# A transformer block with a scan and a mixture of experts: scan and post joined by channel, the residual add moved into the FFN2 loop, a fourth weight slot

**Trace summary.** The page is one execution under the profiler, slowest core; times in us unless marked ns, Lnnn a source line. Parts: engine busy times, 40 slices in busy tenths (PEclk is TensorE's granted clock), DMA queues, the critical chain, the costliest instruction groups (busy, mean ns, idle before and its releaser), DMA issues.

```text
span 6380.3 us, 56322 instructions; the slowest of 8 cores (6352.4 to 6380.3 us)
## 1 busy us (share of the span) xinstructions
PE 4248.5 (67%) x17824; PEld 1784.1 (28%) x17824; DVE 2051.6 (32%) x2999; ACT 1038.3 (16%) x1559; POOL 301.3 (5%) x263
## 2 busy tenths in 40 slices
PE   1343344444466995789578966897679776986797
PEld 0111111111122332333233422342233332332343
DVE  4202211121224332433333332433153415332333
ACT  1111111111122112201221121111211122112111
POOL 0000000000000100000000100000001000000000
PEclk8576676766778997899789977998889888997899
DMA  2353455555422332333233313332323222332242
GB/s 54 106 198 138 158 196 182 193 186 184 165 88 97 126 130 75 108 115 127 73 113 109 137 58 125 112 132 79 115 101 129 99 99 100 125 125 79 100 145 106
DMA packets 187230, 779.77 MB, mean 122 GB/s; under 512 B 29633, under 2 KB 29761, under 8 KB 113218
## 3 DMA queue, kind: packets, MB, share of 16 engines
q1 hardware_dynamic: 177986, 776.06, 34.2%
q10 hardware_dynamic: 8960, 0.10, 0.1%
HBM read 692.20 MB, written 83.89 MB: 122 GB/s over the span
## 4 chain that ended last, share of the span: by engine, by line
PE 64%; DVE 16%; DMA 10%; ACT 4%; issue 4%; DVEq 1%; SPq 1%; ACTq 0%
PE PB L713 28%; PE PB L750 15%; PE PB L572 8%; PE PB L605 7%; DMA RING<-scr_gu 2%; DMA RING<-scr_w 2%; DVE ZS L427 2%; DMA scr_gu<-RING 2%; DVE PB L407 2%; ACT BFIN L381 2%; PE PB L386 2%; DVE ZS L433 1%; PE PB L543 1%; DMA RING<-scr_dp 1%; PE PB L458 1%
## 5 line engine op out<-in xcount | busy, mean ns | idle before, releaser
L713 PE MATMUL PB<-BFIN,RING 128*128 128x512 bf16 x8192 | 1884.4, 394 | 505.2 <-DMA RING<-scr_gu 435.4
L713 PEld LDWEIGHTS PB<-BFIN,RING 128*128 128x128 bf16 x8192 | 818.5, 101 | 1558.1 <-issue 671.1
L750 PE MATMUL PB<-PRD,RING 128*128 128x512 bf16 x4096 | 977.2, 403 | 321.5 <-DVE PRD L732 118.9
L572 PE MATMUL PB<-BFIN,RING 128*128 128x512 bf16 x2048 | 512.9, 413 | 492.1 <-DMA RING<-scr_w 346.3
L726 DVE TENSOR_TENSOR UPE<-PB,CBE 128x512 f32<-128x512 f32 x512 | 354.2, 692 | 1246.2 <-PE PB L713 1241.2
L750 PEld LDWEIGHTS PB<-PRD,RING 128*128 128x128 bf16 x4096 | 415.7, 103 | 883.0 <-issue 463.8
L756 DVE TENSOR_TENSOR ACC<-PB,ACC 128x512 f32<-128x512 f32 x512 | 354.2, 692 | 857.8 <-PE PB L750 855.0
L732 POOL TENSOR_TENSOR PRD<-SG,UPE 128x512 bf16<-128x512 bf16 x256 | 297.1, 1160 | 5937.1 <-DVE UPE L726 5883.0
L605 PE MATMUL PB<-G,RING 128*128 128x512 bf16 x2048 | 469.1, 388 | 71.8 <-DMA RING<-scr_w 36.2
L720 ACT ACTIVATE SG<-PB 128x512 bf16<-128x512 f32 x512 | 304.0, 597 | 1215.1 <-PE PB L713 1202.5
L572 PEld LDWEIGHTS PB<-BFIN,RING 128*128 128x128 bf16 x2048 | 211.5, 104 | 793.5 <-issue 590.7
(11 more groups left out here) (104 smaller groups left out, 1715.0 us busy)
## 6 DMA issues: line engine op xcount, KB each, us to landing
RING<-scr_gu SPq DMA_DIRECT2D x256, 1024.0 KB, 5.1
RING<-scr_w SPq DMA_DIRECT2D x128, 1024.0 KB, 5.7
RING<-scr_dp SPq DMA_DIRECT2D x128, 1024.0 KB, 5.8
RING<-guT SPq DMA_DIRECT2D x256, 256.0 KB, 6.6
scr_gu<-RING SPq DMA_DIRECT2D x32, 1024.0 KB, 3.9
RING<-dpT SPq DMA_DIRECT2D x128, 256.0 KB, 6.2
X<-xT SPq DMA_DIRECT2D x64, 256.0 KB, 5.2
RING<-w1T SPq DMA_DIRECT2D x64, 256.0 KB, 6.2
```

The lines of the kernel that those rows point to most:

```text
L572: mmm = opi("tensor", "T", lambda E, k=k, fc4=fc4, b=b, slot=slot: E.matmul(PB[b][:], slot[:, k * 512 + fc4 * 128: k * 512 + (fc4 + 1) * 1 ...
L713: mmm = opi("tensor", "T", lambda E, k=k, fc4=fc4, b=b, slot=slot, BFIN=BFIN: E.matmul(PB[b][:], slot[:, k * 512 + fc4 * 128: k * 512 + (f ...
L750: mmm = opi("tensor", "T", lambda E, k=k, oc4=oc4, b=b, slot=slot: E.matmul(PB[b][:], slot[:, k * 512 + oc4 * 128: k * 512 + (oc4 + 1) * 1 ...
```

**Starting point.**

| what | before |
|---|---|
| time, median of 3 runs (lowest to highest) | 6729.86 us (6454.34 to 7022.51) |
| the profiled execution's own time | 6381.9 us |
| its span (slowest core) | 6380.3 us |
| mean granted TensorE clock, this core | 0.829 |
| busy: PE / DVE / ACT / POOL | 4248.5 / 2051.6 / 1038.3 / 301.3 us |
| chain that ended last: PE / DVE / DMA / ACT | 64% / 16% / 10% / 4% |
| cast of half a slab: DVE / ACT, mean | 1227 / 1906 ns |
| write of a slab / its load, issue to landing | 3.9 / 5.1 us (scr_gu) |

**Reference program.**

```python
h = ln(x) @ W_to.T                        # 512 columns: 256 real, 256 imaginary
# per token: s = s*decay + 0.1*u, rotated by omega, clipped to [-10, 10]
x2 = x + 0.1 * (scan(h) @ W_from.T)
h = gelu(ln(x2) @ W_ffn1.T + b1) @ W_ffn2.T + b2      # 4096 hidden
x3 = x2 + 0.1 * h
y = layernorm(x + x3)
# mixture of 8 experts, top 2; every expert is computed for every token
for e in range(8):
    gate, up = split(y @ gate_up[e].T)    # 1024 each
    acc += combine[e][:, None] * ((silu(gate) * up) @ down[e].T)
out = layernorm(y + acc)
```

**Modification.** The scan step and the two post steps become two steps, each with the two scans and the post of one channel; the buffers YR and YI of the scan shrink to one channel, and the chain has 13 steps instead of 14, with `chain_plan` as it was. The ring gets a fourth slot. The add of x (before the post norm) stands behind each x3 in FFN2's loop instead of in a loop of its own behind FFN2.

```diff
-        YR = sb("YR", [128, 2 * T]);  YI = sb("YI", [128, 2 * T])
+        YR = sb("YR", [128, T]);  YI = sb("YI", [128, T])
-        RING = sb("RING", [128, 3 * 4096], BF16)
+        RING = sb("RING", [128, 4 * 4096], BF16)
-        NRS = 3
+        NRS = 4
...
-            def s_scan():
-                for ch in range(2):
-                    opi("vector", "V", lambda E, ch=ch: E.tensor_tensor_scan(out=xc(YR, ch), data0=xc(DFU, ch), data1=xc(VR, ch), initial=STR[:, ch:ch + 1], op0=OP.mult, op1=OP.add))
-                    opi("vector", "V", lambda E, ch=ch: E.tensor_tensor_scan(out=xc(YI, ch), data0=xc(DFU, ch), data1=xc(VI, ch), initial=STI[:, ch:ch + 1], op0=OP.mult, op1=OP.add))
-            steps.append(s_scan)
-
-            def s_post(ch):
+            def s_sp(ch):
+                opi("vector", "V", lambda E, ch=ch: E.tensor_tensor_scan(out=YR[:, 0:T], data0=xc(DFU, ch), data1=xc(VR, ch), initial=STR[:, ch:ch + 1], op0=OP.mult, op1=OP.add))
+                opi("vector", "V", lambda E, ch=ch: E.tensor_tensor_scan(out=YI[:, 0:T], data0=xc(DFU, ch), data1=xc(VI, ch), initial=STI[:, ch:ch + 1], op0=OP.mult, op1=OP.add))
...
-            steps.append(lambda: s_post(0))
-            steps.append(lambda: s_post(1))
+            steps.append(lambda: s_sp(0))
+            steps.append(lambda: s_sp(1))
...
-        def emit_ffn2(i, g_ms):
+        def emit_ffn2(i, g_ms, u_ms):
...
                     bank_free[b] = x3_ms[oc]
+                    u_ms[oc] = opi("vector", "V", lambda E, oc=oc: E.tensor_tensor(
+                        out=xc(X2, oc), in0=xc(X0, oc), in1=xc(X2, oc), op=OP.add))
...
-            x3_ms = emit_ffn2(i, g_ms)
             u_ms = [None] * KC
-            for k in range(KC):
-                w("vector", x3_ms[k])
-                u_ms[k] = opi("vector", "V", lambda E, k=k: E.tensor_tensor(out=xc(X2, k), in0=xc(X0, k), in1=xc(X2, k), op=OP.add))
+            x3_ms = emit_ffn2(i, g_ms, u_ms)
```

More of the change, by code:

```diff
@@ L107, in build @@
         sems = {}
-        for name in ("SX", "R0", "R1", "R2", "SR", "SO", "T", "V", "S", "G"):
+        for name in ("SX", "R0", "R1", "R2", "R3", "SR", "SO", "T", "V", "S", "G"):
             sems[name] = es.enter_context(nc.semaphore("sem_" + name))
-        STEP = {"SX": 16, "R0": 16, "R1": 16, "R2": 16, "SR": 16, "SO": 16,
+        STEP = {"SX": 16, "R0": 16, "R1": 16, "R2": 16, "R3": 16, "SR": 16, "SO": 16,
                 "T": 1, "V": 1, "S": 1, "G": 1}
@@ L467, in prep @@
                 opi("vector", "V", lambda E, ch=ch: E.tensor_tensor(out=xc(VR, ch), in0=ZS[:, 0:T], in1=cfc(ch, 0, T), op=OP.mult))
-                opi("vector", "V", lambda E, ch=ch: E.tensor_tensor(out=xc(YR, ch), in0=PB[7][:], in1=sfc(ch, 0, T), op=OP.mult))
-                opi("vector", "V", lambda E, ch=ch: E.tensor_tensor(out=xc(VR, ch), in0=xc(VR, ch), in1=xc(YR, ch), op=OP.add))
+                opi("vector", "V", lambda E, ch=ch: E.tensor_tensor(out=YR[:, 0:T], in0=PB[7][:], in1=sfc(ch, 0, T), op=OP.mult))
+                opi("vector", "V", lambda E, ch=ch: E.tensor_tensor(out=xc(VR, ch), in0=xc(VR, ch), in1=YR[:, 0:T], op=OP.add))
                 opi("vector", "V", lambda E, ch=ch: E.tensor_tensor(out=xc(VI, ch), in0=PB[7][:], in1=cfc(ch, 0, T), op=OP.mult))
-                opi("vector", "V", lambda E, ch=ch: E.tensor_tensor(out=xc(YI, ch), in0=ZS[:, 0:T], in1=sfc(ch, 0, T), op=OP.mult))
-                return opi("vector", "V", lambda E, ch=ch: E.tensor_tensor(out=xc(VI, ch), in0=xc(VI, ch), in1=xc(YI, ch), op=OP.subtract))
+                opi("vector", "V", lambda E, ch=ch: E.tensor_tensor(out=YI[:, 0:T], in0=ZS[:, 0:T], in1=sfc(ch, 0, T), op=OP.mult))
+                return opi("vector", "V", lambda E, ch=ch: E.tensor_tensor(out=xc(VI, ch), in0=xc(VI, ch), in1=YI[:, 0:T], op=OP.subtract))
             steps = []
@@ L513, in make_chain @@
             steps.append(s_prep1)
-            def s_scan():
-                for ch in range(2):
-                    opi("vector", "V", lambda E, ch=ch: E.tensor_tensor_scan(out=xc(YR, ch), data0=xc(DFU, ch), data1=xc(VR, ch), initial=STR[:, ch:ch + 1], op0=OP.mult, op1=OP.add))
-                    opi("vector", "V", lambda E, ch=ch: E.tensor_tensor_scan(out=xc(YI, ch), data0=xc(DFU, ch), data1=xc(VI, ch), initial=STI[:, ch:ch + 1], op0=OP.mult, op1=OP.add))
-            steps.append(s_scan)
-            def s_post(ch):
-                opi("vector", "V", lambda E, ch=ch: E.tensor_tensor(out=xc(VR, ch), in0=xc(YR, ch), in1=cfc(ch, 1, T + 1), op=OP.mult))
-                opi("vector", "V", lambda E, ch=ch: E.tensor_tensor(out=xc(VI, ch), in0=xc(YI, ch), in1=sfc(ch, 1, T + 1), op=OP.mult))
+            def s_sp(ch):
+                opi("vector", "V", lambda E, ch=ch: E.tensor_tensor_scan(out=YR[:, 0:T], data0=xc(DFU, ch), data1=xc(VR, ch), initial=STR[:, ch:ch + 1], op0=OP.mult, op1=OP.add))
+                opi("vector", "V", lambda E, ch=ch: E.tensor_tensor_scan(out=YI[:, 0:T], data0=xc(DFU, ch), data1=xc(VI, ch), initial=STI[:, ch:ch + 1], op0=OP.mult, op1=OP.add))
+                opi("vector", "V", lambda E, ch=ch: E.tensor_tensor(out=xc(VR, ch), in0=YR[:, 0:T], in1=cfc(ch, 1, T + 1), op=OP.mult))
+                opi("vector", "V", lambda E, ch=ch: E.tensor_tensor(out=xc(VI, ch), in0=YI[:, 0:T], in1=sfc(ch, 1, T + 1), op=OP.mult))
                 opi("vector", "V", lambda E, ch=ch: E.tensor_tensor(out=xc(VR, ch), in0=xc(VR, ch), in1=xc(VI, ch), op=OP.subtract))
@@ L526, in s_post @@
                 opi("vector", "V", lambda E, ch=ch: E.tensor_scalar(out=STR[:, ch:ch + 1], in0=VR[:, ch * T + T - 1: ch * T + T], scalar1=10.0, scalar2=-10.0, op0=OP.min, op1=OP.max))
-                opi("vector", "V", lambda E, ch=ch: E.tensor_tensor(out=xc(VI, ch), in0=xc(YI, ch), in1=cfc(ch, 1, T + 1), op=OP.mult))
-                opi("vector", "V", lambda E, ch=ch: E.tensor_tensor(out=xc(YR, ch), in0=xc(YR, ch), in1=sfc(ch, 1, T + 1), op=OP.mult))
-                opi("vector", "V", lambda E, ch=ch: E.tensor_tensor(out=xc(VI, ch), in0=xc(VI, ch), in1=xc(YR, ch), op=OP.add))
+                opi("vector", "V", lambda E, ch=ch: E.tensor_tensor(out=xc(VI, ch), in0=YI[:, 0:T], in1=cfc(ch, 1, T + 1), op=OP.mult))
+                opi("vector", "V", lambda E, ch=ch: E.tensor_tensor(out=YR[:, 0:T], in0=YR[:, 0:T], in1=sfc(ch, 1, T + 1), op=OP.mult))
+                opi("vector", "V", lambda E, ch=ch: E.tensor_tensor(out=xc(VI, ch), in0=xc(VI, ch), in1=YR[:, 0:T], op=OP.add))
                 opi("vector", "V", lambda E, ch=ch: E.tensor_scalar(out=xc(ZB, 2 + ch), in0=xc(VI, ch), scalar1=10.0, scalar2=-10.0, op0=OP.min, op1=OP.max))
```

**Estimate beforehand.** Savings counted only where TensorE, 64% of the last-ending chain, stands still: 48 + 65 + 36 = 149 us of 6,382, giving 6,235 undisturbed or about 6,305 from the lowest timed 6,454; stated 6,300 us, range 6,180 to 6,640.

**Outcome.** New time over old: 0.9707, so faster.

| what | before | after |
|---|---|---|
| time, median (lowest to highest) | 6719.77 us (6377.8 to 7041.9, 10 runs) | 6665.69 us (6210.71 to 6880.78, 9 runs) |
| ratio of undisturbed runs | 1 | 0.9707, 95% interval 0.9625 to 0.9788 |
| median undisturbed core of the profiled execution | 6373.3 us (8 cores) | 6205.0 us (4 cores) |
| mean granted clock of these cores | 0.829 to 0.830 | 0.836 |

What follows compares the result with a forecast made beforehand.

Steps and rivals of the forecast that it cites:

- Scan chain: TensorE's wait for the second post step, 7.3 us a tile, ends one expert earlier; with slower matmuls 65 us over seven tiles.
- The slower matmuls behind a wait: W_from matmuls and the 128 behind the post-step wait run slower, 29.51 instead of 27.75 us; counted within 10 us a tile.
- Fused adds: After FFN2, seven of eight residual adds run while TensorE fills banks: about 6.0 us in each of 8 tiles, 48 us.
- Fourth slot, FFN2 of tile 0: Six waits for FFN2's weight slabs, 71.9 us in all, lose cast and write, about half: 36 us.
- Fourth slot, start-up: Start-up, before the first FFN1 matmul: the prediction gave no saving there.
- The strongest way to the other side: Denser stream lowers the granted clock from 0.829 to 0.77; matmuls grow 325 us, about 6,560 us; slower by over 2%: 0.05.

**Why the change came out faster, and where the prediction was right and wrong.**

Three savings add up, and the largest, the main cause, is the order of one step: undisturbed cores went from 6373.3 to 6205.0 us, 168 us. VectorE's last post step, for which the W_from matmuls wait, used to follow expert 6 directly in front of them; with 13 steps instead of 14 under an unchanged plan it follows expert 5 and runs under expert 6's matmuls. That order alone, set in the old kernel by one number of the plan and without any joining, took 62 us off; with the joined steps kept and only the order put back, the changed kernel lost 104 us, since then the second channel's scans stand in the wait as well (10.0 us a tile instead of 7.3). The adds of x put back behind FFN2 cost 54 us, and the fourth slot taken away 39 us. 62 + 54 + 39 = 155 of 168 us; the other 13 us were not taken apart, though experts 6 and 7 lost 68.0 us on core 7 with the whole change and 58.5 with the order alone.

**Scan chain: right in mechanism and in size, wrong in where it counts.** Forecast were 10 us in each of seven tiles, put down as 65 us (seven times 10 is 70): 7.3 us of waiting and the matmuls slowed behind it. On core 7 experts 6 and 7 of six tiles lost 68.0 us, 11.3 a tile. Tile 0, which was counted as a seventh, gave little there: 2.8 us on this core, and 2 to 5 us on the eight cores with the order alone. Probably that is because TensorE waits there for each of these experts' slabs to be cast, written and loaded all the same (11 to 20 us each).

**The slower matmuls behind a wait: right.** Before, TensorE stood still for 7.3 us behind expert 6, and then four W_from matmuls took 1.88 us, 0.47 us each, against 0.26 us (1.04 us for four) without the stop: the granted clock was 0.60 in the stretch with the stop, a mix of the levels 1.2 and 2.4 GHz (0.50 under the last W_from matmuls), against 1.00 after the change. So the wait cost some 4 us more than its own length in each tile (11.3 less 7.3). The Trainium skill, in TensorE: Matmul & The Clock Gate, the part on the HAM clock gate, says "the default state is throttled, and activity releases the throttle"; the trace agrees here: the clock was 0.50 under the last W_from matmuls behind the wait and 1.00 under most of the 128 that follow, and these 128 took 29.51 us, without the wait 27.75 us.

**Fused adds: right.** Forecast were 48 us, 6.0 a tile, from running seven of the eight adds while TensorE still fills banks; the FFN2 and post norm stretch of tiles 1 to 7 lost 5.9 us a tile, and putting the adds back cost 45.8 us in these stretches of all eight tiles and 54 us on the median core.

**Fourth slot, FFN2 of tile 0: right in mechanism, too large.** The forecast was that of six waits of 12 us, cast and write, about half, would go: 36 us. The six waits fell from 71.9 to 44.4 us, 27.5 us, and with three slots the stretch took 22.3 us more again. The casts and the write did move under the matmuls, but the next slab's f32 read, cast and write then set the pace: the read is issued only behind the load of the slab before, and from one slab's matmuls to the next one's it is, for instance, 18.0 us, and TensorE still waits 5.9 to 8.5 us a slab. That the experts' slabs would keep their waits held: 435.4 us before, 440.3 after. That no slot would help the later tiles held too: their longest wait for a slab, 190.3 us over six tiles before, was 184.3 us after and 188.4 us with three slots.

**Fourth slot, start-up: left out of the sum.** With three slots a weight read in start-up took a slot that VectorE freed only after it had built the tables, and ScalarE's casts for the first layer norm stood behind that read. FFN1 began 13.7 us earlier with the change, and with three slots 9.8 us of that went again. This omission and the slot's overestimate in FFN2 nearly cancel, so that the sum's closeness is in part luck.

**The sum and the range: the step that failed is the starting time.** The sum was 149 us, 2.3% of 6,382, and so faster by over 2%; the ratio is 0.9707, 2.9%, with an interval of 2.1 to 3.8%. For an undisturbed run the text had 6,235 us, and such runs took 6,211 to 6,225. But the stated time and its range, 6,300 us and 6,180 to 6,640, took the savings off the lowest timed run of before, 6,454 us, as if the median would be a run like that. It was not an undisturbed run (those took 6,378 to 6,398 us), and it lies 266 us below the median of the ten times before, 6,720 us. That median went to 6,666 us, only 54 us down: five of the nine times after, 6,666 to 6,881 us, have a die with a lower granted clock. The range was widened only to 6,640 although two of the three times before, 6,730 and 7,022, lay above that. The savings taken off the median before give 6,571 us, inside the range; on which side of the gap between 6,225 and 6,666 us the median of nine falls is chance, for four of them lie below it and five above.

**The strongest way to the other side did not come.** It was a lower granted clock from denser work. On undisturbed cores the clock rose from 0.829 to 0.836. It goes with the stops: with the order alone it was 0.834, and with the order put back in the changed kernel 0.827 to 0.829.

**What to carry to other kernels.**

When one engine's steps are dealt out between another's stages, look in the chain of waits for the step that directly precedes its own consumer, and move it one stage earlier: here one number of a plan was worth 62 us. By the stages of core 7, which got 58.5 us shorter, 43.6 us of that were the wait itself; the rest is, as far as the trace shows, matmul time lost at the lower clock behind it. A further buffer pays where the wait is for the buffer itself; where program order puts the work behind something else, it brings nothing: the experts' casts in tile 0 behind evictions, the later tiles' FFN1 load behind the stores of the tile before. That load is the longest wait left there, some 31 us a tile; issuing it ahead of the stores is the next thing to try, and no run here shows what it gives. A range for a median must be built on the median's own spread, not on the undisturbed runs that the argument is about.

**What the runs showed of the hardware that was not expected.**

Not every stop cost TensorE its clock. After the change the W_from matmuls stop for about 1.2 us between groups of four, waiting for VectorE, and the granted clock of that stretch is 1.00; before it, behind the stop of 7.3 us, it was 0.50 under the last of them.
